# Attention kernel: two row tiles used in turn, row normalisation in place and spread over three units

### Which function is being tuned?

```python
def layer_norm(x, gamma, beta, eps=1e-05):
    mu = jnp.mean(x, axis=-1, keepdims=True)
    var = jnp.var(x, axis=-1, keepdims=True)
    return (x - mu) * jax.lax.rsqrt(var + eps) * gamma + beta

def _L0_xattn_ref(x, kv, padding_mask, ...):      # x (2, 2048, 512), kv (2, 128, 512)
    xn = layer_norm(x, g_x, b_x)
    kvn = layer_norm(kv, g_kv, b_kv)
    q = (xn @ w_q).reshape(B, N1, 16, 32).transpose(0, 2, 1, 3)
    ...
    attn = jnp.einsum('bhqd,bhkd->bhqk', q, k) * SCALE
    attn = jnp.where(mask == 0, MASK_FILL, attn)
    out = jnp.einsum('bhqk,bhkd->bhqd', jax.nn.softmax(attn, axis=-1), v)
    return out.transpose(0, 2, 1, 3).reshape(B, N1, C) @ w_proj + b_proj

x = x + jnp.tanh(g_xattn[0]) * _L0_xattn_ref(_layernorm(x), ctx, mask, ...)
x = x + jnp.tanh(g_ffn[0]) * _L0_ffn_ref(_layernorm(x), ...)
```

### Which lines change?

Chunks use `x_in` and `x_norm` in turn: a chunk is loaded into one of them and normalised in place. A load now waits until the PE has transposed the chunk before last. The statistics move from the first unit of a chunk's period to the last of the period before, in two halves on either side of `queries_lo`. Two tiles are normalised in the next unit and one on either side of `queries_lo` in the one after. The chain of row scales on POOL moves with the statistics, to the end of POOL's step. The ninth chunk keeps its four normalisations in one place.

```diff
--- before.py
+++ after.py
@@ -325,7 +325,7 @@
              "wq_hi_ready", "wq_lo_ready", "wp_hi_ready", "wp_lo_ready", "bias_scaled", "fill_ready", "k_top_ready",
              "k_rest_ready", "k_hi_loaded", "k_pack_loaded", "v_first", "v_bounded", "v_summed", "v_scaled", "v_ready", "wp_scaled",
              "setup_over"))
-        x_loaded = sem("x_loaded")
+        x_loaded = [sem("x_loaded0"), sem("x_loaded1")]
         res_loaded = [sem("res_loaded0"), sem("res_loaded1")]
         last_res_loaded = [sem(f"last_res_loaded{n}") for n in range(2)]
         q_stored, q_packed, max_packed = ([sem(f"{name}{n}") for n in range(2)] for name in ("q_stored", "q_packed", "max_packed"))
@@ -369,6 +369,14 @@
                 v, at = vectors[n], n * KB
                 eng.dma_start(vec_rows[at:at + v.shape[0] // P, :], v.rearrange("(n p) -> n p", p=P)).then_inc(vec_loaded, 16)
 
+        def x_rows(c):
+
+            return x_in if c % 2 == 0 else x_norm
+
+        def normal_rows(i, c):
+
+            return x_rows(c) if real(i, KB * c, UNITS) else x_norm
+
         def in_tail(i, k):
 
             return isinstance(i, int) and PER * i + k >= UNITS - 3
@@ -414,8 +422,8 @@
                         for stored in x1_stored:
                             sp.wait_ge(stored, 16 * TT // 2)
                     sp.lower_val(source.offset * 4)
-                    after(sp, norm_ready, TT * n)
-                    sp.dma_start(x_in[:, :, :], source).then_inc(x_loaded, 16)
+                    after(sp, xt_turned, KB * (n - 1))
+                    sp.dma_start(x_rows(c)[:, :, :], source).then_inc(x_loaded[c % 2], 16)
 
             def step(i, k):
                 if real(i, k + 1, UNITS):
@@ -582,7 +590,8 @@
                 after(pe, xt_f_ready, job)
                 after(pe, x1_ready, job - AHEAD - 5)
                 for t in range(TT):
-                    last = nc.tensor.transpose(ps_xp[:, t * P:(t + 1) * P], x_norm[:, t, n * P:(n + 1) * P], ident[:, :])
+                    last = nc.tensor.transpose(ps_xp[:, t * P:(t + 1) * P], normal_rows(i, k // KB)[:, t, n * P:(n + 1) * P],
+                                               ident[:, :])
                 last.then_inc(xt_turned, 1)
 
             def project(i, k, blocks):
@@ -871,13 +880,15 @@
                     after(dve, x1_stored[k % 2], 8 * (tile - k % 2))
                 nc.vector.tensor_tensor(x1_out[k % 2][:, :], proj_bank(i, k)[:, :], residual(i, k), ALU.add).then_inc(x1_ready, 1)
 
-            def row_stats(i, c):
+            def row_stats(i, c, tiles=range(TT)):
                 if not real(i, KB * c, UNITS + KB):
                     return
                 chunk = 2 * i + c
-                after(dve, x_loaded, 16 * (chunk + 1))
-                for t in range(TT):
-                    nc.vector.bn_stats(stats[:, t, :], x_in[:, t, :]).then_inc(stats_some, 1)
+                after(dve, x_loaded[c % 2], 16 * (i + c // 2 + 1))
+                for t in tiles:
+                    nc.vector.bn_stats(stats[:, t, :], x_rows(c)[:, t, :]).then_inc(stats_some, 1)
+                if TT - 1 not in tiles:
+                    return
                 after(dve, rstd_ready, chunk)
                 after(dve, stats_some, TT * (chunk + 1))
                 nc.vector.memset(pause[:, :], 0.0)
@@ -885,16 +896,28 @@
                     last = nc.vector.bn_aggr(mean_var[:, t, :], stats[:, t, :])
                 last.then_inc(stats_ready, 1)
 
-            def normalise_rows(i, c):
-                if not real(i, KB * c, UNITS + KB):
-                    return
+            def normalise_rows(i, c, tiles=range(TT)):
                 chunk = 2 * i + c
                 after(dve, rstd_ready, chunk + 1)
                 after(dve, stats_ready, chunk + 1)
-                after(dve, xt_turned, KB * chunk)
-                for t in range(TT):
-                    nc.vector.tensor_scalar(x_norm[:, t, :], x_in[:, t, :], mean_var[:, t, 0:1], ln_r[:, t:t + 1],
+                if not real(i, KB * c, UNITS):
+                    dve.wait_ge(xt_turned, UNITS)
+                for t in tiles:
+                    nc.vector.tensor_scalar(normal_rows(i, c)[:, t, :], x_rows(c)[:, t, :], mean_var[:, t, 0:1], ln_r[:, t:t + 1],
                                             ALU.subtract, ALU.mult).then_inc(norm_ready, 1)
+
+            def rows_in_step(i, k, half):
+
+                c = k // KB + 2
+                spread = not isinstance(i, int) or 2 * i + c >= 2 and real(i, KB * c, UNITS)
+                if k % KB == 3 and (not isinstance(i, int) or 2 * i + c + 1 >= 2):
+                    row_stats(i, c + 1, range(TT // 2 * half, TT // 2 * (half + 1)))
+                if k % KB == 0 and spread and half == 1:
+                    normalise_rows(i, c, range(TT // 2))
+                if k % KB == 1 and spread:
+                    normalise_rows(i, c, range(TT // 2 + half, TT // 2 + half + 1))
+                if k % KB == 1 and not spread and real(i, KB * c, UNITS + KB) and half == 1:
+                    normalise_rows(i, c)
 
             def step(i, k):
                 if real(i, k + 1, UNITS):
@@ -903,12 +926,12 @@
                     add_residual(i, k - 6)
                 if real(i, k + 1, UNITS):
                     take_max(i, k + 1, (2, 3))
+                if k == FIRST:
+                    row_stats(i, 0)
+                rows_in_step(i, k, 0)
                 if real(i, k + 2, UNITS):
                     queries_lo(i, k + 2)
-                if k % KB == 0 and k != -KB:
-                    row_stats(i, k // KB + 2)
-                if k % KB == 1:
-                    normalise_rows(i, k // KB + 2)
+                rows_in_step(i, k, 1)
                 if real(i, k - 1, UNITS):
                     invert_sums(i, k - 1)
                 if real(i, k, UNITS):
@@ -1075,24 +1098,30 @@
                 nc.gpsimd.tensor_tensor(ln_r2[:, :], ln_a[:, :], expo[:, 0, :], ALU.pow).then_inc(ln_step, 1)
                 after(pool, ln_step, 6 * chunk + 6)
                 nc.gpsimd.tensor_tensor(ln_r[:, :], ln_r1[:, :], ln_r2[:, :], ALU.mult).then_inc(rstd_ready, 1)
-                if not real(i, KB * c, UNITS):
-                    pool.wait_ge(tanh_ready, 2)
-                    nc.gpsimd.tensor_tensor(ln_s2[:, :], ln_a[:, :], expo[:, 1, :], ALU.pow).then_inc(ln_step, 1)
-                    after(pool, ln_step, 6 * chunk + 7)
-                    nc.gpsimd.tensor_tensor(u_scale[:, :], ln_s2[:, :], gates[:, 1:2].to_broadcast([P, TT]), ALU.mult)
+
+            def sum_scales():
+
+                pool.wait_ge(tanh_ready, 2)
+                nc.gpsimd.tensor_tensor(ln_s2[:, :], ln_a[:, :], expo[:, 1, :], ALU.pow).then_inc(ln_step, 1)
+                pool.wait_ge(ln_step, 6 * NCHUNK + 7)
+                nc.gpsimd.tensor_tensor(u_scale[:, :], ln_s2[:, :], gates[:, 1:2].to_broadcast([P, TT]), ALU.mult)
 
             def step(i, k):
                 if real(i, k + AHEAD, UNITS + KB):
                     x_lo(i, k + AHEAD)
                 if real(i, k - 5, UNITS):
                     bias_residual(i, k - 5)
-                if k % KB == 0 and k != -KB:
-                    row_scales(i, k // KB + 2)
+                if k == FIRST:
+                    row_scales(i, 0)
                 if real(i, k, UNITS) and not in_tail(i, k):
                     probabilities_lo(i, k, 2)
                     probabilities_lo(i, k, 3)
                 if real(i, k - 1, UNITS):
                     outputs_lo(i, k - 1)
+                if k % KB == 3 and (not isinstance(i, int) or 2 * i + k // KB + 3 >= 2):
+                    row_scales(i, k // KB + 3)
+                if isinstance(i, int) and PER * i + k == UNITS:
+                    sum_scales()
 
             done = [0]
```

### What does the profiler show before the change?

One profiled execution on the slowest core, in us unless ns is written; L12 is line 12 of the kernel. 1 busy time (PEld: TensorE's weight loads), 2 busy tenths in 40 slices (PEclk: granted clock), 3 DMA queues, 4 the chain that ended last, 5 costly groups with the idle time before them and its releaser, 6 DMA issues.

```text
span 1150.8 us, 15091 instructions
## 1 busy us (share of the span) xinstructions
PE 1077.0 (94%) x5179; PEld 839.8 (73%) x5179; DVE 641.9 (56%) x1050; ACT 389.0 (34%) x612; POOL 334.8 (29%) x338
## 2 busy tenths in 40 slices
PE   4778889899899878999999999999999999999998
PEld 3445666666566556888888888888888888888887
DVE  5667887887888757765335335335235335335212
ACT  3467657576667723331121121121111111111110
POOL 4446566574676442202102102102102102012000
PEclk9889999998999989999999999999999999999999
DMA  7665575666665668501002001001100100200101
GB/s 261 155 195 154 168 207 166 185 179 193 180 193 144 180 218 282 212 1 73 1 1 73 1 1 55 19 1 39 37 1 19 55 1 1 73 1 1 38 1 37
DMA packets 61185, 109.31 MB, mean 95 GB/s; under 512 B 9368, under 2 KB 10560, under 8 KB 60608
## 3 DMA queue, kind: packets, MB, share of 16 engines
q1 hardware_dynamic: 58632, 104.11, 29.8%
q10 hardware_dynamic: 2488, 4.34, 1.2%
HBM read 72.51 MB, written 33.55 MB: 92 GB/s over the span
## 4 chain that ended last, share of the span: by engine, by line
PE 61%; DVE 1%; issue 0%; ACT 0%; DVEq 0%
PE ps_z L1277 10%; PE ps_z L1279 10%; PE ps_z L1278 10%; PE ps_y L222 10%; PE ps_y L221 10%; PE ps_y L223 10%; PE ps_h L1291 1%; DVE x_in L1397 0%; DVE x L1360 0%; DVE y_hi L1337 0%; DVE w_lo L178 0%; DVE w_f L172 0%; ACT w_hi L163 0%; DVE y_lo L1339 0%; DVEq L48 0%
## 5 line engine op out<-in xcount | busy, mean ns | idle before, releaser
L1337 DVE CAST y_hi<-y_f 128x512 fp32r<-128x512 f32 x128 | 63.2, 494 | 377.6 <-ACT y_f L1312 377.6
L1312 ACT ACTIVATE y_f<-ps_y,cols 128x512 f32<-128x512 f32 x128 | 88.2, 689 | 536.2 <-PE ps_y L223 536.1
L1277 PE MATMUL ps_z<-w_hi,y_hi 128*128 128x512 f32 x512 | 202.0, 395 | 3.2 <-DVE w_lo L178 3.2
L221 PE MATMUL ps_y<-xt_hi,w_hi 128*128 128x512 f32 x512 | 199.3, 389 | 1.5 <-PEq L258 1.5
L1279 PE MATMUL ps_z<-w_hi,y_lo 128*128 128x512 f32 x512 | 199.5, 390 | 0.0
L223 PE MATMUL ps_y<-xt_hi,w_lo 128*128 128x512 f32 x512 | 199.3, 389 | 0.0
L222 PE MATMUL ps_y<-xt_lo,w_hi 128*128 128x512 f32 x512 | 199.2, 389 | 0.0
L1278 PE MATMUL ps_z<-w_lo,y_hi 128*128 128x512 f32 x512 | 199.1, 389 | 0.0
L1277 PEld LDWEIGHTS ps_z<-w_hi,y_hi 128*128 128x128 f32 x512 | 96.2, 188 | 22.6 <-DVE w_lo L178 3.7
L221 PEld LDWEIGHTS ps_y<-xt_hi,w_hi 128*128 128x128 f32 x512 | 96.1, 188 | 22.1 <-issue 2.1
L1279 PEld LDWEIGHTS ps_z<-w_hi,y_lo 128*128 128x128 f32 x512 | 96.1, 188 | 20.4
(11 more groups left out here) (171 smaller groups left out, 1587.4 us busy)
## 6 DMA issues: line engine op xcount, KB each, us to landing
q_pack<-q_dram SPq DMA_DIRECT2D x96, 256.0 KB, 4.0
x_in<-in_x SPq DMA_DIRECT2D x8, 1024.0 KB, 7.2
q_dram<-q_hi SPq DMA_DIRECT2D x32, 256.0 KB, 3.0
q_dram<-q_lo SPq DMA_DIRECT2D x32, 256.0 KB, 2.9
x_dram<-x_out SPq DMA_DIRECT2D x32, 256.0 KB, 4.2
x_res<-in_x SPq DMA_DIRECT2D x30, 256.0 KB, 3.9
q_raw<-in_L_ffn_fc_q SPq DMA_DIRECT2D x6, 1024.0 KB, 18.1
s_raw<-in_L_ffn_fc_scales SPq DMA_DIRECT2D x6, 1024.0 KB, 17.1
```

Source lines behind the costliest of these rows:

```text
L221: nc.tensor.matmul(out, s_hi, m_hi, start=(k == 0), stop=False)
L1277: nc.tensor.matmul(ps_z[t][:, :], hi, w2_hi[:, f, :], start=(f == 0), stop=False)
L1312: nc.scalar.activation(y_f[f % 2][:, :], ps_y[f % 2][:, :], ACT.Silu, bias=b1_c[:, f:f + 1]).then_inc(y_f_ready, 1)
```

### How long did it take before?

| | |
|---|---|
| median of three runs | 1156.68 us (1154.11 to 1160.51) |
| profiled execution | 1152.6 us, its span 1150.8 us |
| PE busy | 1077.0 us (94%) |
| DVE, ACT, POOL busy | 641.9, 389.0, 334.8 us |
| PE waiting for the maxima of the DVE (L827), 100 to 420 us | 22.7 us in 13 waits, the longest 3.0 us |
| row statistics (L880) | 36 of 676 ns (median) |
| row normalisations (L896) | 36, 536 to 1530 ns, median 544 ns |
| load of a chunk's rows, issue to landing | 4.2 to 8.4 us |

### What was predicted before the run?

The prediction took the PE to bound the attention stage, delayed by the DVE once per chunk. Six chunks at 2 us plus 2 us made 14 us off 1156.7, so 1142 us, between 1127 and 1156.

### Faster or slower?

The edit saved 0.5% of the run time.

The changed kernel takes 1149.26 us (median of 14 runs) and the kernel before 1155.7 us (median of 14 runs). The ratio is 0.995, 95% interval 0.9933 to 0.9966: about 6 us faster, where 14 us had been forecast. The profiled execution took 1149.18 us, its span is 1147.4 us.

The account below looks back on a forecast made before the run.

Parts of the forecast that it names:

- The TensorE is the bound, and loses about 5 us per chunk to the lateness of the VectorE: Attention stage: PE busy throughout an undisturbed unit; late DVE normalisations and statistics cost 5.2 us per chunk of four units.
- The scales come too late and make a new wait: After q_lo: row scales ready at 197.3 us, DVE asks at 194.4, so it stands still for 2.9 us.
- The pair then takes 1.1 or 1.9 us, 4.0 to 4.8 us of delay in all, and a gap of 2.0 to 2.8: First two normalisations after the 2.9 us wait: 1.1 us, or 1.9 beside busy GpSimd; new PE gap 2.0 to 2.8.
- The pair of `p_lo` takes about 1.8 us undisturbed, and a unit absorbs about 2.0 us of delay: DVE, attention units: p_lo pair 2.98 us against about 1.8 undisturbed; 5.0 us delay made a 3.0 gap, 2.0 absorbed.
- Half of the clock loss, 0.9 us, stays: Behind the new PE gap: perhaps half of the about 1.7 us per chunk lost to the lower granted clock, 0.9.
- So 5.2 us become 2.9 to 3.7, 2 us per chunk: Per attention chunk: remaining gap plus clock loss of 2.9 to 3.7 us replaces 5.2, a gain of about 2 us.
- Six chunks are so spread: Six chunks get the spread statistics and normalisations, each gaining 2 us; the first of the feed-forward keeps its four normalisations together.
- Two us more for the ninth chunk's statistics and the removed waits: First feed-forward chunk, called the seventh in the prediction: 2 us for its statistics and the removed load and x_norm waits.
- The way to a time not faster: Wait plus contended normalisations keep gap and whole clock loss, later-requested load adds about 1 us per chunk: 1160 us; slower 0.09.

### Why 14 us were forecast and 6 came

**Main cause.** The change had spread the VectorE's work well, but it moved the chain of row scales on GpSimd to the end of GpSimd's step, and in the very next unit the VectorE asks for its result. It stands 2.2 us for it (in four of the five chunks, 1.2 in the first). Then it normalises two tiles. GpSimd starts its next large operations at the same moment, since the same chain had held these up, and in three of the five chunks the two took 2.9 or 3.0 us, about 1.5 each, where a median one takes 0.54. The TensorE pays with a gap of 3.2 to 3.3 us per chunk (2.1 in the first) and 1.8 us of lower clock behind it, as against 0.5 to 1.0 and 3.0 us of gaps and 1.8 or 3.4 us of clock before. With the chain alone moved back ahead of two subtractions, the kernel takes 1130.1 us instead of 1149.3, and the gaps behind the VectorE are gone, though in four of the five chunks the two normalisations still take 2.3 to 2.5 us; with the waiting pair of normalisations alone moved one unit later, it takes 1130.0. So the wait is what made slow normalisations cost anything. That the two row tiles take turns is worth nothing by itself: 1155.7 us, the time of the kernel before.

Point by point:

- *The TensorE is the bound, and loses about 5 us per chunk to the lateness of the VectorE.* Right. It was rather more: five chunks took 45.8 us each, and 39.7 with the gaps behind the VectorE gone, 6.1 us.
- *The scales come too late and make a new wait.* Right, 2.2 us where 2.9 were forecast, since the chain took 3.5 us (191.12 to 194.63) and not the 4.2 read before, where two of its small multiplications took 0.59 and 0.52 us beside the VectorE's work, and 0.20 each here.
- *The pair then takes 1.1 or 1.9 us, 4.0 to 4.8 us of delay in all, and a gap of 2.0 to 2.8.* This is the step that failed. The 1.9 was half of the 3.86 us that four normalisations took, a mean over fast and slow ones. In each of the five chunks of the kernel before, the first two took 0.54 us each and only the last two, which ran beside GpSimd's `xt_lo` and `x_res`, took 1.50 to 1.53. One chunk, looked at in two narrow windows, VectorE and then GpSimd:

```profile
205.06 1.00 DVE L896 TENSOR_SCALAR x_norm<-x_in,x_mean_var,ln_r 128x512 f32<-128x512 f32 x2
205.97 2.95 DVE L896 TENSOR_SCALAR x_norm<-x_in,x_mean_var,ln_r 128x512 f32<-128x512 f32 x2
...
205.83 1.37 POOL L1046 TENSOR_TENSOR xt_lo<-xt_f,xt_hi 128x512 fp32r<-128x512 f32 x1 [0.59 <-ACT xt_f L734]
207.16 1.47 POOL L1032 TENSOR_TENSOR x_res<-x_res,bp_rows 128x512 f32<-128x512 f32 x1
```

In the changed kernel the pair starts together with these two operations, so it has the price of the slow half, 2.9 us and not 1.9. The delay was 5.1 us, and the gap 3.3.
- *The pair of `p_lo` takes about 1.8 us undisturbed, and a unit absorbs about 2.0 us of delay.* The 1.8 was itself partly beside GpSimd (in such a pair the first took 1.04 us, and `x_res` ran); with no large GpSimd operation beside it the pair takes 1.25. What counts is the wait, the normalisations and the `p_lo` pair together: less 3.5 us, they gave the gap in four of the five chunks (6.8 us made 3.3), and again with GpSimd made to wait (6.5 made 2.9). With the chain moved back they were 2.4 and 1.25, 3.6 in all, and made no gap. So a unit absorbed about 2.3 us over the undisturbed pair.
- *Half of the clock loss, 0.9 us, stays.* This failed too: it was 1.8 us behind each of the five gaps. The kernel before lost 1.8 in three and 3.4 in two of the chunks compared.
- *So 5.2 us become 2.9 to 3.7, 2 us per chunk.* Measured 45.8 to 44.3, 1.4 us. Of these, about 0.5 is gap (17.8 us over five chunks before, 15.2 after) and 0.6 clock (12.2 us before, 9.0 after); 0.3 was not traced.
- *Six chunks are so spread.* Only five of them had a gap to lose. The first spread chunk falls into the setup, where the kernel before shows no such gap. Together with the smaller gain per chunk: 7.2 us, where 12 were forecast.
- *Two us more for the ninth chunk's statistics and the removed waits.* Nothing measured stood behind this term. The ninth chunk took 45.1 us instead of 44.0, and the turns alone gave nothing: there was no wait of the kind in the loop to remove. The term was wrong in sign.
- *The way to a time not faster: a gap as long as before with the whole clock loss, and a load asked for too late.* The first half came true (3.3 and 1.8 us). The second did not: from 100 to 420 us the VectorE never waited for a load.
- Not foreseen: statistics one unit earlier met a row load still on its way in the setup (2.5 us of wait, 1.8 us of lateness; with that one chunk put back as before the setup was as early as before, but by two units into the next chunk it was only 0.3 us ahead of the changed kernel). And in the profiled execution the changed kernel starts its feed-forward part 6.1 us ahead and is only 3.3 ahead 100 us later. These windows show what lies between, in the changed kernel:

```profile
435.00:440.00 5.00, 1.79 (x8) 1.21 (x7) 3.75 (x4) 1.72 (x2) 0.45 (x1) 0.89 1.01 217
440.00:445.00 5.00, 5.00 (x13) 3.89 (x13) 3.85 (x5) 1.63 (x2) 0.00 (x0) 0.50 1.03 410
```

and in the kernel before, at the same wait of 3.2 us for the first weights:

```profile
440.00:445.00 5.00, 2.60 (x12) 1.82 (x10) 3.75 (x4) 1.69 (x2) 1.59 (x2) 1.00 0.85 177
445.00:450.00 5.00, 4.17 (x18) 3.47 (x19) 3.85 (x5) 1.67 (x3) 0.00 (x0) 1.00 1.03 416
```

The granted clock fell to half (0.50, the lower of its two levels) behind that wait in one and stayed at 1.00 in the other. Why was not tested. The medians differ by more (6.4 us) than the two profiled spans (3.4); whether the clock falls there in every execution is not shown. In the two profiled executions the whole sum is: 7.2 us gained in the five chunks, 1.8 lost in the setup, 1.1 lost in the ninth chunk, 1.8 gained in the rest of the attention, and 2.8 lost in the first 100 us of the feed-forward part, 3.3 us in all.

The slow pair is contention, and letting GpSimd wait does not cure it: with GpSimd held until the pair was done, the pair took 1.0 us, the subtractions behind it 3.3 instead of 1.7, and the kernel 1145.7 us. The Trainium skill, page "SBUF — State Buffer", section "SBUF: two separate sides", describes such a mechanism: a VectorE operation in a two-port mode, or one with two SBUF inputs against a GpSimd operation that reads SBUF, needs a pair of ports that GpSimd uses too; whichever of the two starts first holds it for its whole instruction, and the other blocks. The trace agrees in its times: in the changed kernel the two slow normalisations end at 196.16 and 197.59 us, 0.28 and 0.29 us after the GpSimd operations that had started ahead of them (195.88 and 197.30). Which mode the VectorE ran in, no trace here shows.

### What carries over to other kernels?

When work is moved off a crowded engine's path, look up who produces its operands and when that producer's in-order queue gets to them; here one misplaced chain of seven tiny operations cost 19 of 26 us (1149.3 and 1130.1 us, from 1155.7). Slack absorbs delay up to a limit, and only what is over it shows: 2.4 us of slow normalising was free, 2.9 us of it behind a 2.2 us wait was a gap of 3.3 us plus the clock behind it. And a mean over a group that runs partly beside another engine is no price for any of its members: look which of them overlap, price each by that (here 0.54 or 1.5 us), and ask which will overlap after the change.

### What did the runs show of the hardware that was not expected?

- Contention between VectorE and GpSimd is pushed about, not removed, by making one wait: 2.92 and 1.70 us for the pair of normalisations and the two `p_lo` subtractions behind it became 1.00 and 3.29.
- Each of the twelve slow normalisations looked at, in three kernels, ended 0.27 to 0.29 us after a GpSimd operation did. In the pair at 194.67 us they took 1.49 and 1.51 us, where one alone takes 0.54.
- The clock's loss behind a gap of the TensorE does not follow the gap's length. It was 1.8 us behind five gaps of 2.1 to 3.3 us in the changed kernel and, before, 1.8 behind three and 3.4 behind two of about 3.0. In the kernel before, a gap of 2.0 us (ending at 352.45) and one of 3.2 (at 445.83) had none behind them, and neither had those of 0.5.
